# Down projection of a transformer layer: from five column chunks with eight plain products to eight chunks with seven block products

### What does this kernel compute?

```python
# x: (2, 4096, 2048); attention with 16 heads over 4 key/value groups, causal
x = layernorm(x + attention(x))
h = fwht(x * SU_ug) / 64                      # Hadamard transform over 2048
a = silu(h @ W_gate.T * (ws_gate * 64)) * (h @ W_up.T * (ws_up * 64))      # 8192 wide
a = fwht(a * SU_dp) / 64                      # Hadamard transform over 8192
x = layernorm(x + a @ W_down.T * (Wscale_dp * 64))                         # W_down: (2048, 8192)
```

### What was edited?

The work is cut anew. A chunk is now one token half by 512 columns, so there are eight, the four of the first half and then the four of the second. In a chunk the 512 tokens, the 8192 channels and the 512 columns are each cut in two, and the 2 x 2 block product is made of seven block products instead of eight. A product needs sums or differences of blocks of the tokens ("forms", made once for each token half) and of blocks of Wdown (made anew for each piece, thus twice over), and the four output blocks are sums of the products. A product has one PSUM bank, 256 columns for each of two tiles of 128 tokens; a chunk has eight granules, one for each piece of Wdown, with 56 matmuls of 256 columns each. The forms, the sums of Wdown and eight additions a chunk are VectorE's, four copies from PSUM a chunk are ScalarE's. Wdown is cast to bf16 into a scratch tensor in DRAM during attention and the up and gate projections (32 DMAs), and each piece is then loaded twice as bf16, into seven buffers. The second token half stays in DRAM until chunk 3 and is loaded over the first. Its second stage runs in chunks 3 and 4. Tokens of the first half are normalized and stored in chunks 5 and 6; those of the second half all end with the last chunk.

The core of the diff (lines that are removed are left out):

```diff
+O_F1W = O_XM
+O_F52 = O_XM + 16 * K1
+O_WP = [O_XQ + 8 * K1, 112 * K1, 120 * K1, O_XQ + 16 * K1, O_XQ, O_T2 + 16 * K1, O_T2 + 24 * K1]
+NWP = len(O_WP)
+O_WSUM = [O_T2, O_T2 + 6 * K1]
+O_WROW = O_T2 + 12 * K1
...
+P_ORDER = (4, 2, 5, 1, 7, 3, 6)
+BANK_OF = {4: 0, 2: 4, 5: 2, 1: 5, 7: 3, 3: 1, 6: 6}
+FORM_STEP = {2: 1, 5: 1, 1: 2, 7: 3, 6: 3}
+CHUNKS = [(p, c) for p in range(2) for c in range(4)]
...
+def second_slots():
+    first = [(0, 0, k) for k in range(6) for _ in range(2)] + [(0, 0, 6)] + \
+        [(0, g, k) for g in range(1, 7) for k in range(7)]
+    second = [(3, g, k) for g in range(3, 8) for k in range(7)] + \
+        [(4, g, k) for g in range(5) for k in range(7)]
+    at = {}
+    for x in range(EARLY, 64):
+        at.setdefault(first[x - EARLY], []).append(x)
+    for x in range(64, 128):
+        at.setdefault(second[x - 64], []).append(x)
+    return at
...
+FORMS = {(3, 5): 0, (3, 6): 1, (3, 7): 2, (4, 0): 3, (4, 2): 4, (4, 3): 5, (4, 4): 6, (4, 5): 7}
+RESIDUALS = {q: {2: (0, 1), 3: (2, 3)} for q in (1, 2, 3, 7)}
+RESIDUALS[4] = {1 + t: (t,) for t in range(4)}
+RESIDUALS[5] = RESIDUALS[6] = {2: (0, 1, 2, 3)}
...
+            def bank_free(m, q):
+                copies, adds = 4 * q, 8 * q
+                if m in (4, 5, 1):
+                    pe.wait_ge("c_copy", copies + {4: 2, 5: 3, 1: 4}[m])
+                if m != 4:
+                    pe.wait_ge("c_add", adds + {2: 4, 5: 2, 1: 3, 7: 5, 3: 7, 6: 8}[m])
...
+            for q in range(8):
+                p = CHUNKS[q][0]
+                for g in range(8):
+                    n = 8 * q + g
+                    w, ws = wp[n % NWP], wps[n % 2]
+                    pe.wait_ge("wd_sums", 3 * (n + 1))
+                    for k, m in enumerate(P_ORDER):
+                        for x in SECOND.get((q, g, k), []):
+                            second(x)
+                        if (q, g, k) == (0, 0, 2):
+                            pe.wait_ge(*second_done(EARLY - 1))
+                            first_stage(NU - 1, 7)
+                        for y in range(64 * p + 8 * g, 64 * p + 8 * g + 8):
+                            pe.wait_ge(*second_done(y))
+                        if m in FORM_STEP:
+                            pe.wait_ge("forms", 3 * (8 * p + g) + FORM_STEP[m])
+                        if g == 0:
+                            product_bank(q, m)
+                        for tp in range(2):
+                            for j in range(4):
+                                at_t = 128 * tp
+                                if m in (3, 7):
+                                    i_ = 4 * g + j + (32 if m == 7 else 0)
+                                    a_ = bts(i_, at_t, at_t + 128)
+                                elif m in (4, 6):
+                                    i_ = 4 * g + j + (32 if m == 4 else 0)
+                                    a_ = bts(i_, 256 + at_t, 384 + at_t)
+                                elif m == 1:
+                                    o_ = (4 * g + j) * 256 + at_t
+                                    a_ = f1w[:, o_:o_ + 128]
+                                else:
+                                    o_ = (4 * g + j) * 512 + 256 * (m == 2) + at_t
+                                    a_ = f52[:, o_:o_ + 128]
+                                if m in (1, 6, 7):
+                                    o_ = {1: 0, 6: 1024, 7: 2048}[m] + j * 256
+                                    b_ = ws[:, o_:o_ + 256]
+                                else:
+                                    o_ = {2: 0, 4: 1024, 3: 2048, 5: 3072}[m] + j * 256
+                                    b_ = w[:, o_:o_ + 256]
+                                inst = mm(bank(BANK_OF[m], 256 * tp, 256 * tp + 256), a_, b_,
+                                          g == 0 and tp == 0 and j == 0, g == 7 and j == 3)
+                        if g == 7:
                             inst.then_inc(sem["down_mark"], 1)
+                    if g < 7:
                         inst.then_inc(sem["down_mark"], 1)
...
+            def down_sums(n):
+                w, ws = wp[n % NWP], wps[n % 2]
+                dv.wait_ge(f"wd{n % NWP}", 16 * (n // NWP + 1))
+                if n >= 2:
+                    dv.wait_ge("down_mark", piece_end(n - 2))
+                else:
+                    dv.wait_ge("gate_sum", NU - 2)
+                v.tensor_tensor(ws[:, 1024:3072], w[:, 0:2048], w[:, 2048:4096], ALU.add).then_inc(
+                    sem["wd_sums"], 1)
+                v.tensor_tensor(ws[:, 0:1024], w[:, 0:1024], w[:, 3072:4096], ALU.add).then_inc(
+                    sem["wd_sums"], 1)
+                w4 = w.rearrange("p (a e) -> p a e", a=4)
+                dv.wait_ge("wd_sums", 3 * n + 1)
+                v.tensor_tensor(w4[:, 1:3, :], w4[:, 1:3, :], w4[:, 0:4:3, :],
+                                ALU.subtract).then_inc(sem["wd_sums"], 1)
+            def forms(p, g, which=(0, 1, 2)):
+                for y in range(64 * p + 8 * g, 64 * p + 8 * g + 8):
+                    dv.wait_ge(*second_done(y))
+                if p == 0:
+                    dv.wait_ge("product", 7 * NV)
+                    dv.wait_ge("pair_act", 2 * NV)
+                else:
+                    dv.wait_ge("down_mark", granule_end(3, g))
+                if 0 in which:
+                    o_ = 4 * g * HT
+                    v.tensor_tensor(f52[:, o_:o_ + 4 * HT], bt[0][:, o_:o_ + 4 * HT],
+                                    bt[0][:, o_ + 32 * HT:o_ + 36 * HT], ALU.add).then_inc(
+                        sem["forms"], 1)
+                if 1 in which:
+                    v.tensor_tensor(
+                        f1w.rearrange("p (j t) -> p j t", t=256)[:, 4 * g:4 * g + 4, :],
+                        quarter(0, 0, g), quarter(1, 1, g), ALU.add).then_inc(sem["forms"], 1)
+                if 2 in which:
+                    dv.wait_ge("forms", 3 * (8 * p + g) + 1)
+                    to = two_quarters(256, 32 * HT - 256, g)
+                    v.tensor_tensor(to, to, two_quarters(0, 32 * HT + 256, g),
+                                    ALU.subtract).then_inc(sem["forms"], 1)
...
+            def combine(q):
+                copies, adds = 4 * q, 8 * q
+                halves = [b_.rearrange("p (a l e) -> p a l e", a=2, l=2) for b_ in h2p]
+                c11, c12 = halves[0][:, :, 0, :], halves[0][:, :, 1, :]
+                c21, c22 = halves[1][:, :, 0, :], halves[1][:, :, 1, :]
+                def add_product(dst, m, op, copy, add):
+                    dv.wait_ge("down_mark", product_end(q, P_ORDER.index(m)))
+                    if copy:
+                        dv.wait_ge("c_copy", copies + copy)
+                    if add:
+                        dv.wait_ge("c_add", adds + add)
+                    v.tensor_tensor(dst, dst, bank(BANK_OF[m]).rearrange("p (a e) -> p a e", a=2),
+                                    op).then_inc(sem["c_add"], 1)
+                add_product(c21, 2, ALU.add, 1, 0)
+                add_product(c11, 5, ALU.subtract, 3, 0)
+                add_product(c11, 1, ALU.add, 4, 2)
+                add_product(c22, 2, ALU.subtract, 4, 0)
+                add_product(c11, 7, ALU.add, 0, 3)
+                add_product(c12, 3, ALU.add, 3, 0)
+                add_product(c22, 3, ALU.add, 0, 4)
+                add_product(c22, 6, ALU.add, 0, 7)
+            def scale_pair(q, i):
+                dv.wait_ge(f"wrow{q % 2}", 16 * (q // 2 + 1))
+                dv.wait_ge("c_add", 8 * q + 8)
+                for a in range(2):
+                    inst = v.tensor_tensor(h2[2 * i + a], h2[2 * i + a], wrow[q % 2], ALU.mult)
+                inst.then_inc(sem["scaled"], 1)
+            def residual(q, t):
+                if (q, t // 2) == (7, 0):
+                    dv.wait_ge("scaled_last", t + 1)
                 else:
+                    dv.wait_ge("scaled", 2 * q + (t // 2 + 1 if q < 7 else 1))
+                dv.wait_ge(f"res{t}", 16 * (q + 1))
+                v.scalar_tensor_tensor(h2[t], hr[t], a_col[:, 4 * CHUNKS[q][0] + t:
+                                                           4 * CHUNKS[q][0] + t + 1], h2[t],
+                                       ALU.mult, ALU.add).then_inc(sem["h2"], 1)
+                dv.wait_ge("h2", 4 * q + t + 1)
+                stats2(q, t, h2[t])
...
+            forms(0, 0, (1, 2))
+            for q in range(8):
+                p, c = CHUNKS[q]
+                for g in range(8):
+                    n = 8 * q + g
+                    if 1 <= n < 63:
+                        down_sums(n + 1)
+                    if (q, g) == (0, 0):
+                        first_out(NU - 1, 7)
+                    if q == 0 and g < 7:
+                        forms(0, g + 1)
+                    if (q, g) in FORMS:
+                        forms(1, FORMS[q, g])
+                    if q and g == 1:
+                        scale_pair(q - 1, 0)
+                        scale_pair(q - 1, 1)
+                    if q:
```

(176 more changed lines are left out.)

360 lines of the change are left out of this document (124 added, 236 removed).

### What does the profiler show before the change?

One profiled execution on the slowest core, in us unless ns is written; L12 is line 12 of the kernel. 1 busy time (PEld: TensorE's weight loads), 2 busy tenths in 40 slices (PEclk: granted clock), 3 DMA queues, 4 the chain that ended last, 5 costly groups with the idle time before them and its releaser, 6 DMA issues.

```text
span 1924.8 us, 33642 instructions; the slowest of 8 cores (1922.2 to 1924.8 us)
## 1 busy us (share of the span) xinstructions
PE 1886.2 (98%) x11872; PEld 1051.3 (55%) x11872; DVE 962.3 (50%) x1824; ACT 616.3 (32%) x893; POOL 258.5 (13%) x629
## 2 busy tenths in 40 slices
PE   6999999999999999999999999999999999999998
PEld 2688766666665444444444444444447644444467
DVE  0687644444446666666666666666635501103034
ACT  0111288888886122222222222222214300000003
POOL 2000133333332000000000000000001000000001
PEclk9999999999999999999999999999999999999999
DMA  9955623333325366666677666666668774646458
GB/s 151 165 90 88 111 64 88 79 78 78 79 58 97 60 103 106 103 103 102 108 110 110 105 104 102 107 108 106 106 88 192 152 140 88 153 86 153 88 146 270
DMA packets 92147, 212.98 MB, mean 111 GB/s; under 512 B 11920, under 2 KB 51856, under 8 KB 86032
## 3 DMA queue, kind: packets, MB, share of 16 engines
q0 software_dynamic: 34704, 148.55, 45.0%
q1 hardware_dynamic: 57280, 62.27, 14.5%
HBM read 301.12 MB, written 30.93 MB: 173 GB/s over the span
## 4 chain that ended last, share of the span: by engine, by line
PE 95%; DMA 2%; DVE 1%; issue 1%; ACT 1%; POOL 0%; DVEq 0%; SPq 0%; ACTq 0%; POOLq 0%
PE PS L522 95%; DMA AR<-xkv 2%; DMA AR<-wmt 1%; ACT AR L1458 0%; POOL AR L1541 0%; DVE AR L1161 0%; DVE AR L1100 0%; DVE mv L1131 0%; DVE stat L1176 0%; DVE AR L934 0%; ACT AR L1532 0%; DVE rcp L1154 0%; POOL AR L1614 0%; DVE AR L1106 0%; DVE AR L1124 0%
## 5 line engine op out<-in xcount | busy, mean ns | idle before, releaser
L522 PE MATMUL PS<-AR 128*128 128x512 bf16 (+3 forms) x11216 | 1824.8, 321 | 26.3 <-DMA AR<-WkT 15.9
L522 PEld LDWEIGHTS PS<-AR 128*128 128x128 bf16 x11216 | 995.0, 98 | 834.3 <-issue 53.1
L1458 ACT ACTIVATE AR<-PS,negc 128x1024 bf16<-128x1024 f32 (+7 forms) x384 | 323.2, 865 | 90.1 <-PE PS L522 76.5
L1321 DVE TENSOR_TENSOR a_b<-PS,AR 128x512 f32<-128x512 f32 (+1 forms) x16 | 9.5, 621 | 283.0 <-PE PS L522 272.8
L1614 POOL TENSOR_TENSOR AR<-AR,maskb 128x128 bf16<-128x128 bf16 x256 | 112.2, 439 | 189.8 <-ACT AR L1458 167.6
L1253 DVE TENSOR_TENSOR AR<-AR,PS 128x512 f32<-128x512 f32 x58 | 39.9, 687 | 157.1 <-PE PS L522 157.1
L1525 ACT ACT_TABLE_LOAD x1 | 1.3, 1283 | 348.8 <-DVE mv L1385 348.8
L1488 ACT COPY AR<-PS 128x512 f32<-128x512 f32 x58 | 33.7, 580 | 227.4 <-PE PS L522 227.4
L1470 ACT CAST a_b<-PS 128x512 bf16<-128x512 f32 x116 | 62.2, 589 | 88.6 <-PE PS L522 88.6
L1583 POOL DMA_DIRECT2D AR<-WupT x58 | 30.6, 531 | 336.9 <-PE PS L522 336.5
L1583 POOL DMA_DIRECT2D AR<-WgateT x58 | 30.6, 532 | 319.4 <-PE PS L522 305.3
(11 more groups left out here) (128 smaller groups left out, 1067.7 us busy)
## 6 DMA issues: line engine op xcount, KB each, us to landing
AR<-WupT POOLq DMA_DIRECT2D x64, 512.0 KB, 6.7
AR<-WgateT POOLq DMA_DIRECT2D x64, 512.0 KB, 8.5
AR<-WdownP POOLq DMA_DIRECT2D x32, 1024.0 KB, 11.2
AR<-xkv POOLq DMA_DIRECT2D x6, 2048.0 KB, 18.6
AR<-WqT POOLq DMA_DIRECT2D x16, 512.0 KB, 5.8
AR<-xtok SPq DMA_DIRECT2D x16, 512.0 KB, 3.7
scr_h<-AR SPq DMA_DIRECT2D x32, 256.0 KB, 2.4
out<-AR SPq DMA_DIRECT2D x16, 512.0 KB, 5.4
```

What stands on the lines that cost most here:

```text
L522: return nc.tensor.matmul(o, lhsT, rhs, start=start, stop=stop, skip_group_check=True)
L1458: a.activation(ebuf[:, :, cs:], sps[:, :, cs:], AF.Exp, bias=negc[:, 0:1], scale=INV_SQRT_D).then_inc(sem["exp"], 1)
```

### What were the times without the change?

| What | before |
|---|---|
| measured time, median | 1926.67 us |
| span of the profiled execution, slowest core | 1924.8 us |
| spans of the eight cores | 1922.2 to 1924.8 us |
| TensorE (PE) busy | 1886.2 us, 98% |
| VectorE (DVE) busy | 962.3 us, 50% |
| ScalarE (ACT) busy | 616.3 us, 32% |
| GpSimd (POOL) busy | 258.5 us, 13% |
| share of PE in the chain that ended last | 95% |
| matmul waits between 1380 us and the end | 1.8 us for a DMA, 1.3 us for VectorE |
| statistics of 256 columns (BATCH_NORM_STATS2) | 0.42 us each |
| last matmul ends, last activation ends | 1916.14 us, 1920.60 us |

### What happened to the run time?

Run time went up by 0.64%.

The changed kernel took 1938.97 us (median; 1936.86 to 1940.88), the kernel before 1926.59 us beside it: a ratio of 1.0064, 95% interval 1.0049 to 1.0079. It is slower by 0.6%, where 1901 us had been forecast. Runs that were disturbed, with one die slower at a lower clock, are left out of all times and ratios, which leaves one execution of the kernel with half of the token half loaded and two of the one with half of the casts as well.

What follows compares the result with a forecast made beforehand. TensorE was taken to bound the kernel where the change acts: 1926.7 - 51.4 (matmuls) + 17 (stalls) + 11 (tail) = 1904 us, lowered to 1901 us because fewer stalls seemed likelier; range 1885 to 1920 us.

Steps and rivals of the forecast that it cites:

- TensorE's saving: Down projection: 3584 narrow matmuls take 387.5 us instead of 438.9 us, 51.4 us less on the path.
- the boundaries of the chunks: Chunk ends in the down projection: VectorE's work bunches in its one queue, costing an estimated 3 us.
- The tail: From last matmul to end: 20 us instead of 8.7, 11 more, with about 14 us of VectorE work.
- The step that failed: Sum for the whole kernel: 51.4 us saved, 17 of stalls and 11 of tail added, no transfer waits.
- the way to a slower kernel: DMA in each chunk: needs 222 GB/s; at only 199, 54 us a chunk, about 1932 us; slower given 0.07.
- 17 us of stalls: VectorE's bunching at start, boundaries, around chunk 4 and in chunks 5 and 6: 17 us more than before.
- VectorE's bunching: Chunks 5 and 6: VectorE's queue bunches where it waits for fetched rows, costing an estimated 8 us.
- The start and the turn of the token halves: Projection start and around chunk 4: VectorE's bunching costs 3 us at the start, as now, and 6 around chunk 4.

### Why was the prediction wrong?

The forecast was 1901 us, range 1885 to 1920 (its terms add up to 1903.3 us, which stood as 1904); the change made the kernel slower, at 1938.97 us against 1926.59 us. The change cuts the down projection into eight chunks, each one half of the tokens by 512 columns with seven block products instead of eight, and loads every piece of Wdown twice.

**TensorE's saving was sized rightly.** The matmuls of a chunk were to take 48.4 us, 51.4 us less in all, and 3 us were forecast for the boundaries of the chunks. Undisturbed chunks took 48.91 us, boundary included.

**The tail was sized rightly.** The forecast was 20 us from the last matmul to the end, 11 more than before; it was 20.9 us on the slowest core (8.67 us before), because the four last token tiles now end together, and 23.6 us on core 1.

**The step that failed is the one that charged the transfers nothing.** Its sum has no term for waits on transfers. It named the DMA only as the way to a slower kernel, about 1932 us, and priced that as an average, 222 GB/s needed in every chunk against 199 GB/s seen (and without its own 17 us of stalls). The average held no danger: on core 4, 50 us of chunks 1 and 2 moved 224 GB/s and TensorE waited for nothing. The trouble is in the chunks where other traffic is stacked on the loads of Wdown, and most of all in one core of each pair. In chunk 3 the load of the second token half adds 8 MB, and core 4, the slowest, took 73.2 us where the earlier cores took 65. In chunks 5 and 6, in which finished rows are fetched and stored, it took 59.7 and 57.4 us, core 1, the fastest, 49.4 and 49.0; the other earlier cores lost something there too (52 to 56 us each). Together that is 27 us between core 4 and core 1, in waits (6.1 us for the token half, 10.3 us in two waits for ScalarE's copies, whose buffers were still being stored) and in the clock after them, granted at 0.75 for the 20 us around the first of the two. The forecast had 8 us for chunks 5 and 6, as VectorE's bunching; core 4 spent 19.

This is the main cause of the measured outcome. With only half of each piece of Wdown loaded and all else the same, the kernel took 1917.05 us, a ratio to the kernel before of 0.9944 (0.9927 to 0.9961) where the change had 1.0064: 22 us came back, chunk 3 took 65.0 us on all cores, and chunks 5 and 6 49 to 52 us. With only half of the token half loaded, chunk 3 fell to 65.0 us everywhere, chunks 5 and 6 stayed slow, and the kernel took 1934.76 us (one execution). With a buffer of its own for half of the finished rows, and one buffer of Wdown less, the kernel took 1933.82 us: the wait for the stores went, and one for VectorE, which waits for the fetches, came instead.

That the lag falls on one core of each of the pairs 0/1, 2/3, 4/5 and 6/7 is what the traces show. The Trainium skill, "HBM Reference", section "Specifications (TRN2)", says that the two cores of a pair share the bandwidth of their HBM. The rates do not show a core that is held back: in the 40 us from where each core's second stage of chunk 3 begins (1638.9 and 1630.6 us), core 4 moved 299 GB/s and core 5, its partner, 292 GB/s, with their DMA engines busy for 0.99 and 0.93. But the loads of the token half took 12.2 us to land on core 4 and 10.3 us on core 5 (medians). What limits them, the shared memory or each core's own DMA engines, was not separated, as every run changed both cores alike; why one core of a pair pays is open.

The 16 us that still lie between 1917.05 us and the forecast are in the terms that follow; no run took them out together.

**The casts were not charged.** Core 4 came 7.7 us later to the last unit of the gate projection, core 1 2.3 us. Core 4's TensorE stands idle once in attention, for 3.4 us up to 358.8 us, with a clock of 0.77 in the 10 us after it; the other three later cores have such a stretch of 3.1 to 4.2 us in the same place, core 1 one of 0.9 us, and the kernel before none. The trace names nothing that TensorE waited for. A load of query weights issued 8 us before took 13.6 us to land, against a median of 7.7 us, but it landed 2 us after TensorE had gone on, so that it was the cause is not shown. With 31 of the 32 casts left out no core had such a stretch, and all came to the projection within 3 us of each other. So the casts cause the lag; by what path is open, as is why halving the bytes of 25 of them left a lag of 6 to 7 us.

**The second stage through one bank was missed.** The forecast let its tiles cost what their matmuls cost, 0.21 us. Seven products hold seven PSUM banks, so from the 24th tile on all pass through the eighth: product, copy of 0.58 us, next product, 1.20 us, and TensorE has only 1.08 us of work in that time (its 0.21 us for the tile and eight matmuls of 0.108 us). With every second tile left out chunk 0 became 8.5 us shorter for 20 tiles: 0.43 us for each, near the sum of its own 0.33 us and of 0.115 us saved on the tile that stays. For the some 40 such tiles of chunk 0 the chain cost about 4.6 us (40 x 0.115). The Trainium skill, "PSUM — Partial Sum Buffer", section "PSUM bank collisions raise a hardware error", says that two engines must not access the same bank within the same partition at the same time. By that, giving half of the bank to each of two tiles would not loosen the chain; no run here tried it.

**The start and the turn of the token halves were too low.** The last unit of the gate projection took 15.0 us instead of 7.8 us, where "as now" was forecast: nine more tiles of the second stage, 1.9 us, and a wait of 2.9 us in their midst for VectorE, which makes sums of Wdown before it copies the tile that TensorE waits for, with a clock of 0.84 from 1449 to 1460 us. Chunks 3 and 4 took 124.1 us on core 1, where two chunks and 64 tiles are 97.8 + 13.7 = 111.5 us: 12.6 us against 6 forecast. The chain is 64 x 0.115 = 7.4 us of it, and core 1's waits from 1616 to 1750 us are the rest: 3.8 us for VectorE, 1.0 us for ScalarE and 0.4 us for the load.

### What carries over to other kernels?

Price the DMA by chunk, not by kernel: list what is loaded, stored and fetched in each, and look at those where it stacks; a deep buffer of weights protects the weights, not the short chains of store and fetch beside them. Look at the spans of all cores: here the change won 12.5 us on core 1 and lost 15.6 us on core 4, and only the loss counts. When all PSUM banks but one are taken, anything that passes through the last one is a chain of matmul and copy, and costs the difference to the work that lies beside it.

### What was not expected of the hardware?

- With the heavier traffic one core of each pair ran 19 to 27 us behind the other in the profiled execution (1909.7 to 1914.8 us against 1932.0 to 1939.8 us), and the sides changed from one execution to the next, in which the distance was 3 to 27 us; before, all eight ended within 2.6 us.
- The lag starts in attention and grows: 5 to 8 us before the projection, then 6 to 8 us in chunk 3 and 7 to 17 us in the two finishing chunks together. When both cores of a pair came to chunk 3 together, in the run with one cast, both were slow there, at 72.9 to 77.3 us.
